# Linear attention with k rotated by tokens, bias rows ahead of the products, a feed forward by batches, and weights loaded a stage sooner

**Profile.** How to read it: one execution, slowest core, us unless ns; L and a number is a source line. 1 busy time by engine, 2 the same in 40 slices (tenths; PEclk the granted TensorE clock), 3 DMA queues, 4 the chain that set the end, 5 groups by cost and what they waited for, 6 DMA issues and landing times. The chain is left out here.

```text
span 2745.9 us, 60937 instructions
## 1 busy us (share of the span) xinstructions
PE 2496.5 (91%) x22102; PEld 1616.5 (59%) x22102; DVE 2259.3 (82%) x4840; ACT 1623.9 (59%) x2742; POOL 1429.5 (52%) x1184
## 2 busy tenths in 40 slices
PE   6699658999997579999999999999999999999996
PEld 3377445777764335666566666666666656665662
DVE  2488546777775689999999999999999999999982
ACT  2133126888873246666666666666666666666662
POOL 0000004777760167666666666666666666666650
PEclk8799868999997699999999999999999999999996
DMA  1000010000000111111111111111111111111110
GB/s 65 4 7 4 8 39 9 24 23 23 23 8 1 54 37 30 31 30 53 42 30 31 53 43 33 30 53 25 46 29 50 30 46 31 30 30 40 35 27 19
DMA packets 45776, 84.31 MB, mean 31 GB/s; under 512 B 13397, under 2 KB 27205, under 8 KB 44360
## 3 DMA queue, kind: packets, MB, share of 16 engines
q1 hardware_dynamic: 45512, 80.76, 10.9%
HBM read 32.50 MB, written 1.05 MB: 12 GB/s over the span
## 5 line engine op out<-in xcount | busy, mean ns | idle before, releaser
L1527 PE MATMUL w_psP<-w_qkv,w_xs 128*128 128x512 f32 x1152 | 606.8, 610 | 41.5 <-DVE w_bb L1652 28.1
L1727 POOL TENSOR_TENSOR w_ab<-w_ab,w_bb 128x512 f32<-128x512 f32 x384 | 486.5, 1275 | 172.4 <-DVE w_bb L1652 172.4
L1732 POOL TENSOR_TENSOR w_ab<-w_ab,w_nrm 128x512 f32<-128x512 f32 x384 | 396.1, 1046 | 112.3 <-DVE w_nrm L67 112.3
L1737 POOL TENSOR_TENSOR w_pb<-w_pb,w_sm 128x768 f32<-128x768 f32 x192 | 282.6, 1472 | 302.5 <-DVE w_sm L1680 302.5
L1592 ACT ACTIVATE w_sq<-w_psP 128x512 f32<-128x512 f32 x384 | 229.4, 597 | 225.9 <-PE w_psP L1527 157.5
L1011 POOL TENSOR_TENSOR e_glo<-e_hg,e_ghi 128x512 fp32r<-128x512 f32 x192 | 272.3, 1449 | 153.9 <-ACT e_ghi L990 153.9
L1651 DVE TENSOR_TENSOR w_ab<-w_psP,w_tabs 128x512 f32<-128x512 f32 x384 | 262.3, 683 | 27.3 <-ACT w_sq L1592 11.7
L1533 PEld LDWEIGHTS w_psT<-tables_all,w_ab 128*128 128x128 f32 x1536 | 179.7, 141 | 169.9 <-issue 117.9
L1620 ACT ACTIVATE w_pT<-w_psA 128x512 f32<-128x512 f32 (+1 forms) x384 | 227.6, 593 | 65.4 <-PE w_psO L1576 44.4
L1652 DVE TENSOR_TENSOR w_bb<-w_psP,w_tabs 128x512 f32<-128x512 f32 x384 | 261.2, 680 | 0.0
L1658 DVE TENSOR_REDUCE w_nrm<-w_sq 128x8 f32<-128x512 f32 x384 | 254.3, 673 | 1.3 <-ACT w_sq L1592 1.3
(11 more groups left out here) (292 smaller groups left out, 5012.3 us busy)
## 6 DMA issues: line engine op xcount, KB each, us to landing
w_v_even<-tables_layer SPq DMA_DIRECT2D x72, 256.0 KB, 3.1
w_qkv<-in_w_qkv SPq DMA_DIRECT2D x6, 1536.0 KB, 7.4
w_v_even<-tables_layer SPq DMA_DIRECT2D x72, 128.0 KB, 3.0
e_raw<-in_w_moe SPq DMA_DIRECT2D x32, 256.0 KB, 2.7
w_v_even<-w_v SPq DMA_DIRECT2D x24, 256.0 KB, 3.2
w_xs<-H SPq DMA_DIRECT2D x168, 32.0 KB, 1.9
w_o<-in_w_o SPq DMA_DIRECT2D x6, 512.0 KB, 3.8
w_xsf<-H SPq DMA_DIRECT2D x24, 128.0 KB, 2.2
```

What stands on the lines that cost most here:

```text
L1527: pe.matmul(psP[u % 2][:, :], xs[:, 128 * k:128 * (k + 1)], w_qkv[:, ds(layer % 2, 1), 512 * at:512 * at + 512], start=True, stop=True).th ...
L1727: pool.tensor_tensor(a, a, bb[:, i % 2, :], ALU.add).then_inc(s["ad"], 1)
L1732: pool.tensor_tensor(a, a, nrm[k // 2][:, 1, 8 * (i % 8):8 * (i % 8) + 8].unsqueeze(2).to_broadcast([128, 8, DH]), ALU.mult).then_inc(s["n ...
L1737: pool.tensor_tensor(p, p, sm[k % 2][:, :].unsqueeze(2).to_broadcast([128, PAIRS, KEYS]), ALU.mult).then_inc(s["pn"], 1)
```

**Timings so far.**

| | us |
|---|---|
| median of 3 runs | 2741.39 |
| lowest and highest | 2740.1, 2742.93 |
| the profiled execution's own time | 2747.67 |
| its span in the trace | 2745.9 |
| convolutions: their first DMA is issued at, their last result begins at | 28.77, 97.02 |
| their first product starts at, having waited for the weights | 32.85, 5.20 |
| linear attention: first DMA issued at, last result begins at | 98.05, 307.71 |
| one step of the same kind in two successive batches (L775) starts at | 175.29, 186.64 |
| feed forward: first DMA issued at, last result begins at | 308.75, 369.29 |

**Task.**

```python
def linear_attention(x, Wq, bq, Wk, bk, Wv, bv, g, bb):
    q = gelu(x @ Wq + bq) + 0.21
    k = gelu(x @ Wk + bk) + 0.21
    v = x @ Wv + bv
    q_r = rope(q)
    k_r = rope(k)
    ...
    kmean = jnp.mean(k, axis=2, keepdims=True)
    z = 1.0 / (jnp.einsum('bhnd,bhmd->bhnm', q, kmean) + 1e-06)
    kv = jnp.einsum('bhnd,bhne->bhde', k_r, v) / n
    out = jnp.einsum('bhnd,bhde->bhne', q_r, kv) * z
    return layernorm(out + x, g, bb)
...
h = layernorm(h + x, ln0_g, ln0_b)
for i in range(Wq.shape[0]):
    h = linear_attention(h, ...)
f = gelu(h @ W1 + b1) @ W2 + b2
return layernorm(f + h, ln2_g, ln2_b)
```

**Patch.** In the linear attention k is rotated by tokens ahead of its product: VectorE writes k times cosine and, from swapped neighbours and a signed table, k times sine, GpSimd adds the two, and one product with v is left. GpSimd also adds up k over the four tiles of tokens before the product for its mean. The sine side of the rotated q uses one product with the rotation matrix, copied out by ScalarE. The bias of k and v enters each bank by one product of 512 columns, ahead of the four products that it is added to. ScalarE takes over the addition of 0.21 to q, that of 1e-6, and the last step of the normalisation. The copies of H in a buffer of its own go. The order of steps is a new list, written out for all layers without a loop. The feed forward works by single batches in a pipeline, in eight banks. The weights of convolutions, linear attention and feed forward are asked for one stage sooner. For that the four stages are nested in one, whose semaphores are freed together at its end.

```diff
+    signed = sin * np.where(np.arange(D) % 2 == 0, -1, 1).astype(np.float32)
+    out["cos_tok"], out["sin_tok"] = by_tile(cos), by_tile(signed)
...
+    row = np.arange(D) % 32
+    out["bias_rows"] = np.stack([-1.0 * ((row == 1) | (row == 2)), -1.0 * (row == 2), 1.0 * (row < 3)], 1)
...
+    def weights(sp):
+        sp.dma_start(w1[:, :, :].rearrange("p k m -> p (k m)"), c.ins["w_conv1"]).then_inc(s_w, 16)
+        sp.dma_start(w2[:, :, :, :].rearrange("p g k m -> p (g k m)"), c.ins["w_conv2"]).then_inc(s_w, 16)
+        sp.dma_start(cols[:, :], c.ins["cols_conv"]).then_inc(s_w, 16)
+
+    with ExitStack() as inner:
+        outer, c.stage = c.stage, inner
+        adaln(c, 0, 0, weights)
+        c.stage = outer
...
-            for pair in range(NB // UN):
-                it = pair * UN
-                for u in range(UN):
-                    for j in range(C):
-                        if u == 0 and j < 2:
-                            wait(pe, s["hh"], it * C)
-                        else:
-                            wait(pe, s["hh"], (it + u) * C + j - 1)
-                        pe.matmul(psC[j % 2][:, :], w1[:, j * D:(j + 1) * D], c.H[:, ds((it + u) * N, N)], start=True,
-                                  stop=True).then_inc(s["c1"], 1)
-                for u in range(UN):
-                    wait(pe, s["hh"], (it + u + 1) * C)
-                    wait(pe, s["ya"], it)
-                    for j in range(C):
-                        last = pe.matmul(psY[u][:, :], w2[:, j, :], hh[u][:, j, :], start=(j == 0), stop=(j == C - 1))
-                    last.then_inc(s["o"], 1)
-                for u in range(UN):
-                    pe.wait_ge(s["y"], it + u + 1)
-                    for t in range(TILES):
-                        tt = slice(128 * t, 128 * t + 128)
-                        last = pe.transpose(psY[u][:, tt], y[u][:, tt], c.ident[:, :])
-                    last.then_inc(s["tr"], 1)
-                for u in range(UN):
-                    pe.wait_ge(s["yn"], it + u + 1)
-                    for t in range(TILES):
-                        last = pe.transpose(psY[u][:, 128 * t:128 * t + 128], yn[u][:, t, :], c.ident[:, :])
-                    last.then_inc(s["back"], 1)
...
+            def hidden(b):
+                for j in range(C):
+                    wait(pe, s["hh"], (b - 1) * C + j + 1)
+                    pe.matmul(psC[j][:, :], w1[:, j * D:(j + 1) * D], c.H[:, bb(b)], start=True, stop=True).then_inc(s["c1"], 1)
+
+            def outputs(b):
+                wait(pe, s["y"], b - 1)
+                for j in range(C):
+                    pe.wait_ge(s["hh"], b * C + j + 1)
+                    last = pe.matmul(psY[b % 2][:, :], w2[:, j, :], hh[b % 2][:, j, :], start=(j == 0), stop=(j == C - 1))
+                last.then_inc(s["o"], 1)
+
+            def by_tokens(b):
+                pe.wait_ge(s["y"], b + 1)
+                wait(pe, s["ya"], b - 1)
+                for t in range(TILES):
+                    tt = slice(128 * t, 128 * t + 128)
+                    last = pe.transpose(psN[b % 2][:, tt], y[b % 2][:, tt], c.ident[:, :])
+                last.then_inc(s["tr"], 1)
+
+            def by_features(b):
+                pe.wait_ge(s["yn"], b + 1)
+                for t in range(TILES):
+                    last = pe.transpose(psN[b % 2][:, 128 * t:128 * t + 128], yn[b % 2][:, t, :], c.ident[:, :])
+                last.then_inc(s["back"], 1)
+            pe.wait_ge(w.sem, 48)
+            hidden(0)
+            for b in range(NB):
+                if b + 1 < NB:
+                    hidden(b + 1)
+                if b:
+                    by_tokens(b - 1)
+                outputs(b)
+                if b:
+                    by_features(b - 1)
+            by_tokens(NB - 1)
+            by_features(NB - 1)
...
+            def normalised(b):
+                act.wait_ge(s["rs"], b + 1)
+                wait(act, s["back"], b - 1)
+                for t in range(TILES):
+                    last = act.activation(yn[b % 2][:, t, :], psN[b % 2][:, 128 * t:128 * t + 128], ACT.Identity,
+                                          bias=rs[b % 2][:, 3, t:t + 1], scale=rs[b % 2][:, 0, t:t + 1])
+                last.then_inc(s["yn"], 1)
...
+                rsqrt(dve, ch, rs[u][:, 0, :], mv[u][:, :, 1], rs[u][:, 1, :], rs[u][:, 2, :], 1e-12, ALU.add,
+                      (halves, guesses))
+                dve.scalar_tensor_tensor(out=rs[u][:, 3, :], in0=mv[u][:, :, 0], scalar=-1.0, in1=rs[u][:, 0, :],
+                                         op0=ALU.mult, op1=ALU.mult).then_inc(s["rs"], 1)
...
+            for b in range(NB):
+                total(b)
+                scales(b)
+                if b:
+                    result(b - 1)
...
+    def loads(sp):
+        for layer in range(LAYERS):
+            sp.dma_start(wqkv[layer][:, :], c.ins["w_qkv0"][layer]).then_inc(s_w[layer], 16)
+            sp.dma_start(bias[32 * layer:32 * layer + 32, :], c.ins["b_kv0"][layer].to_broadcast([32, 4 * D])).then_inc(s_c, 16)
+        sp.dma_start(lcols[:, :, :], c.ins["cols_la"]).then_inc(s_c, 16)
+
+    with ExitStack() as inner:
+        outer, c.stage = c.stage, inner
+        convolutions(c, loads)
+        c.stage = outer
+
+    with ExitStack() as inner:
...
-    ORDER = {
-        "pe": "q0 r3- kv0 t2- o3- x0 a0 kv1 r0 q1 t3- o0 x1 a1 kv2 r1 q2 t0 o1 x2 a2 kv3 r2 q3 t1 o2 a3 x3",
-        "act": "hs0 a123- qg0 kg0 H2- v0 hs1 a120 kg1 v1 qg1 hs2 H3- hs3 a121 kg2 v2 qg2 H0 a122 kg3 qg3 H1 v3",
-        "dve": "n2- kmm3- kvm3- qc0 kc0 y3- n3- kmm0 kvm0 kc1 qc1 y0 n0 kmm1 kvm1 kc2 qc2 y1 n1 kmm2 kvm2 kc3 qc3 y2",
-    }
...
+        ORDER = {
+            "pe": """
+                o3-- q0- t2-- x0- kv1- a0- q1- r0- d0- t3-- o0- a1- x1- kv2- r1- d1- o1- t0- q2- x2- a2- kv3-
+                r2- q3- d2- t1- o2- a3- x3- kv0 r3- d3-""",
+            "act": """
+                na0- zd1- v2- h0- qg2- qp2- kg3- na1- k12- qg3- zd2- h1- v3- qp3- k13- kg0 zd3- v0 na2- h2- qg0
+                v1 kg1 qp0 na3- k10 qg1 zd0 qp1 h3- k11 kg2""",
+            "dve": """
+                qc1- zr0- qs1- yz0- yr0- km1- k01- nb0- rs0- ks2- kc2- zr1- yz1- yr1- nb1- k02- km2- rs1- qc2-
+                qs2- ks3- kc3- zr2- qc3- qs3- yz2- yr2- km3- k03- nb2- rs2- kc0 zr3- ks0 yz3- yr3- nb3- qs0 rs3-
+                k00 km0 qc0 kc1 ks1""",
+            "pool": """
+                ku2- kr2- ku3- kr3- ku0 kr0 ku1 kr1""",
+        }
+
+        def layers(name, step):
+
+            words = [(word.rstrip("-"), word.count("-")) for word in ORDER[name].split()]
+            for i in range(LAYERS + max(late for _, late in words)):
+                for word, late in words:
+                    if 0 <= i - late < LAYERS:
+                        b = int(word[-1])
+                        step(word[:-1], b, (i - late) * NB + b, i - late)
...
+                        for j in range(2):
+                            pe.matmul(psK[u][:, j, :], ones[rows, :], bias3[rows, :], start=True, stop=False,
+                                      skip_group_check=True)
+                        for t in range(TILES):
+                            last = pe.matmul(psK[u][:, t // 2, (t % 2) * 256:(t % 2 + 1) * 256],
+                                             c.H[:, b * N + t * 128:b * N + (t + 1) * 128], wqkv[layer][:, D:3 * D],
+                                             start=False, stop=True, skip_group_check=True)
...
-                    for t in range(TILES):
-                        last = pe.matmul(psA[u][:, 2 * D:3 * D], kg[u][:, t, :], c.ones_n[:, :],
-                                         start=(t == 0), stop=(t == TILES - 1))
-                    last.then_inc(s["a"], 1)
...
+                        for t in range(TILES):
+                            pe.matmul(psA[u][:, 0:D], kc[u][:, t, :], vv[u][:, t, :], start=(t == 0), stop=(t == TILES - 1))
+                        pe.wait_ge(s["ku"], g + 1)
+                        pe.matmul(psA[u][:, 2 * D:3 * D], ku[u][:, :], c.ones_n[:, :], start=True, stop=True).then_inc(s["a"], 1)
...
+                    elif kind == "r":
+                        pe.wait_ge(s["k0"], g + 1)
+                        pe.wait_ge(s["km"], g + 1)
+                        pe.matmul(psA[u][:, D:2 * D], c.rot[:, :], kvm[u][:, 0, :], start=True, stop=True).then_inc(s["r"], 1)
...
+                    elif kind == "qp":
+                        wait(act, s["d"], g - 1)
+                        act.wait_ge(s["qg"], g + 1)
+                        act.activation(qp[u][:, :], qg[u][:, :], ACT.Identity, bias=c21[:, 0:1]).then_inc(s["qp"], 1)
...
+                    elif kind == "k1":
+                        wait(act, s["o"], g - 1)
+                        act.wait_ge(s["r"], g + 1)
+                        act.activation(kvm[u][:, 1, :], psA[u][:, D:2 * D], ACT.Copy).then_inc(s["k1"], 1)
+                    elif kind == "zd":
+                        wait(act, s["zr"], g - 1)
```

(174 more changed lines are left out.)

419 lines of the change are left out of this document (217 added, 202 removed).

**After the run.** The edit saved 2.2% of the run time.

The changed kernel takes 2680.75 us (median of 4 runs, 2677.35 to 2686.41), against 2742.16 us for the kernel before beside it (median of 4, 2740.1 to 2743.39). The ratio is 0.9779, with a 95% interval from 0.9761 to 0.9797. The predicted 2681 us with a range from 2664 to 2702 holds the time; which terms of its sum held is another matter.

What follows compares the result with a forecast made beforehand. The prediction took TensorE, busy without a gap, to set the linear attention's pace, with VectorE its equal after the change. Terms 39 + 7 - 2 + 13 + 3 = 60 us gave 2681 us, between 2664 and 2702.

Steps and rivals of the forecast that it cites:

- The steady pace of a batch: Linear attention: a batch falls from 11.35 to 8.9 us; sixteen times 2.45 gives 39 us.
- TensorE's share: Linear attention: after products for sine, mean, rotation and bias go, TensorE needs about 8.1 us for a batch.
- VectorE's share: Linear attention: VectorE's instructions fall from about 10.0 to about 8.3 us of a batch, becoming TensorE's equal.
- its allowance for gaps between the two engines: Linear attention: TensorE at 8.1 and VectorE at 8.3 us, so close, leave gaps, hence 8.9 us a batch.
- The chain of hand-overs through GpSimd: Linear attention: new hand-overs between VectorE, GpSimd and ScalarE; the forecast 8.9 us a batch implies they do not hold it.
- The bias rows and the start of the stage: Start of linear attention: TensorE's 11.13 us wait for bias rows falls by about 7 us, with loads done and half the columns.
- A deeper pipeline: Linear attention: filling and draining the pipeline gives some 2 us of the gain back.
- The feed forward from 61 to 48 us: Feed forward: loses the 5.5 us wait for weights and 3.7 us waits for normalised tokens; 13 us less.
- The convolutions 3 us sooner: Convolutions: they start 3 us sooner, counted as 3 us of gain.
- The way to the other side: Linear attention: hand-overs or a lower clock hold a batch at 14 us or more, about 2760 us; chance of slower 0.02.

**Why the prediction was right, and where its terms were off.**

The predicted 2681 us was met by the measured 2680.75 us. The main cause of the gain is the work taken from TensorE in the linear attention, which it had filled without a gap. With TensorE's products put back as repeats, and everything else of the change left in place, a batch went from 9.13 back to 11.49 us and the stage from 158.3 to 196.5 us, against 205.1 us before. So the stage gained 46.8 us, and 38.2 us of that goes with TensorE's work. That a batch fell below 10.0 us also needed the work taken from VectorE, whose instructions filled 10.0 us of a batch before; no run put that work back. In the traces the changed stages gave 63.7 us, where 60 were forecast; the terms:

- **The steady pace of a batch, forecast 8.9 us and 39 us in sum: mis-sized.** The fifteen intervals between the sixteen batches gave 34.8 us (170.0 to 135.2). Of the 4.2 us too many, 2.4 come from taking the saving of a batch sixteen times instead of fifteen. The rest is the pace: 9.13 us over a whole layer of four batches, 9.01 as the mean of the fifteen intervals.
  - TensorE's share was forecast at about 8.1 us and was 8.42 busy (33.69 us in a layer of 34.32) once GpSimd was silent. A part of that is a reading: the four products of k and v with their biases were put at 3.4 us by four equal pairs, and took 3.26 by their starts, so less could be saved.
  - VectorE's share was the larger miss. Its instructions were forecast to fill 8.3 us of a batch, by durations from a stage in which GpSimd was idle. With GpSimd's sums left out they filled 8.1 us (68.65 us of eight batches, less 4.1 us of waits), and a batch took 8.58 us. Beside the sums they filled 9.0 us (73.03 us less 0.8), and so set the pace: the products of q and k with the tables took 949, 983 and 824 ns instead of 671 to 686.
  - The forecast 8.9 us came near because its allowance for gaps between the two engines was larger than the 8.58 us without GpSimd's sums show, and so covered a part of this stretching by luck. The step that failed is to price an instruction by a row from another neighbourhood, without asking which engine now runs beside it.
- **The chain of hand-overs through GpSimd fits beside the other batches, implied by the forecast pace: right.** TensorE waited 0.5 us in eight batches for GpSimd's sum, 0.3 us at a time and not several.
- **The bias rows and the start of the stage, 7 us less: right.** It was 6.7 us less. From the stage's first load to its first product it went from 10.06 (98.05 to 108.11) to 3.33 us (97.45 to 100.78).
- **A deeper pipeline gives 2 us back in filling and draining: wrong in sign.** From the stage's first product to the first reciprocal it took 22.1 us before and 13.7 after, 8.4 us less; draining took 0.9 us more. The new order begins with k and v of the first batch, whose chain is the longest, while the old one began with q. The mean granted clock over this stretch was 0.72 of full speed before, 0.85 after, and 0.74 with the products put back. With TensorE's products put back under the new order this stretch took 19.5 us, so 5.8 of the 8.4 us go with TensorE's work and the clock, and about 2.6 are left for the order. How the 5.8 us divide between work and clock is open.
- **The feed forward from 61 to 48 us: right.** From its first instruction to the next stage's first product it went from 61.6 to 47.7 us, 13.9 us less. With the old feed forward alone put back, wait and stage took 14.6 us more.
- **The convolutions 3 us sooner: half right.** Their first product came 2.2 us sooner, but they then took 1.6 us longer, so the linear attention began 0.6 us sooner. Their length moved between 62.3 and 66.8 us in the five executions of the changed kernel and its variants, by the same products, at mean granted clocks from 0.89 to 0.83. So this term drowns in that.
- **The way to the other side**, a new chain of hand-overs or a lower clock holding a batch at 14 us, did not come: the clock stayed at its full level at 95% TensorE.

So the sum was right by terms whose errors went against each other: 4 us too much for the pace and 2.4 us for the convolutions, 9.5 us too little for filling and draining, 0.9 us too little for the feed forward and 0.3 too much for the start. That the total came so near is luck in part.

**What to carry to other kernels.**

When an engine is busy without a gap, work taken from it is worth its full time only down to the next engine's need; price that next engine by rows taken under the neighbours that it will have. A sum moved to GpSimd that reads SBUF is not free for VectorE: here a 0.90 us saving on TensorE kept 0.21 us, while a sum of two products in one PSUM bank would have cost 3 us in the whole stage. And a whole-kernel time that wanders by 10 us in stages nobody touched can't judge a change of 3 us; the stage's own length in the trace can.

**What the runs showed of the hardware that was not expected.**

**VectorE and GpSimd hold each other up for most of an instruction.** This is the timeline of VectorE and GpSimd of the kernel after.

```profile
150.67 0.69 DVE L878 SCALAR_TENSOR_TENSOR la_qc<-la_qg,tables_layer 128x512 f32<-128x512 f32 x1
150.81 1.69 POOL L948 TENSOR_TENSOR la_kc<-la_kc,la_ks 128x512 f32<-128x512 f32 x1 [1.37 <-DVE la_ks L870]
...
165.86 0.69 DVE L878 SCALAR_TENSOR_TENSOR la_qc<-la_qg,tables_layer 128x512 f32<-128x512 f32 x1
166.41 0.73 POOL L953 TENSOR_TENSOR la_ku<-la_kg 128x256 f32<-128x256 f32 x1 [4.69 <-ACT la_kg L828]
166.47 1.22 DVE L878 SCALAR_TENSOR_TENSOR la_qs<-la_qg,tables_layer 128x512 f32<-128x512 f32 x1
...
169.30 1.27 POOL L948 TENSOR_TENSOR la_kc<-la_kc,la_ks 128x512 f32<-128x512 f32 x1 [1.30 <-DVE la_kc L864]
169.61 1.52 DVE L878 SCALAR_TENSOR_TENSOR la_qc<-la_qg,tables_layer 128x512 f32<-128x512 f32 x1
171.05 0.68 DVE L878 SCALAR_TENSOR_TENSOR la_qs<-la_qg,tables_layer 128x512 f32<-128x512 f32 x1
```

GpSimd's sum runs from 169.30 to 170.57. VectorE's product beside it begins at 169.61, takes 1.52 us and ends 0.56 us after the sum, where one of 0.68 us that began with the sum's end would end 0.68 us after it. The product at 166.47 ends 0.55 us after GpSimd's instruction in the same way. It goes the other way too: GpSimd's sum at 150.81 begins while a product of VectorE runs (150.67 to 151.36) and takes 1.69 us instead of 1.27. The Trainium skill, "SBUF — State Buffer", section "Who interferes with whom", says that a VectorE instruction with two SBUF inputs contends with a GpSimd instruction that reads SBUF, that contention for the shared ports is an exclusive lock, and that a VectorE instruction with at most one SBUF input, outside the modes that use two ports, does not contend. The trace agrees: the products with tables (two SBUF inputs) went from 671 to 949 ns on average, single ones to 1.52 us, the overlaps above look like one engine waiting for the other, and the add with one operand in PSUM stayed at 688 ns.

**The granted clock of an untouched stage differs from one execution to the next.** The causal attention was the same code in all six profiled executions, and these are its windows, from its first product to the next stage's (before; after; with the old feed forward):

```profile
836.66:934.19 97.53, 78.54 (x274) 46.45 (x275) 54.65 (x116) 32.61 (x66) 0.00 (x0) 0.68 0.00 1
```

```profile
772.39:860.18 87.79, 68.19 (x275) 40.70 (x275) 54.45 (x116) 32.82 (x66) 0.00 (x0) 0.78 0.00 1
```

```profile
787.49:895.54 108.05, 89.71 (x274) 54.74 (x275) 54.71 (x116) 32.34 (x66) 0.00 (x0) 0.56 0.00 0
```

The instructions are the same, VectorE is busy for 54.5 to 54.7 us in each, and the length goes from 87.8 to 108.1 us as the mean granted clock goes from 0.78 to 0.56 of the full 2.4 GHz. The other three had 91.3 us at 0.74, 97.5 at 0.68 and 102.4 at 0.61. TensorE has idle stretches in this stage, after which its clock falls to the lower of its two levels: in the kernel after it is busy 2.38 of the 5 us from 782.39, and the granted clock is 0.50 in the 5 us behind them. How long it stays there differs: 0.51 of the full clock over 15 us (797.39 to 812.39) in the kernel after, 0.50 over 40 us (802.49 to 842.49) with the old feed forward. The four runs of the changed kernel follow the same line: 2677.35, 2680.41, 2681.09 and 2686.41 us at mean clocks of 0.957, 0.955, 0.952 and 0.949. So 10 of the 70 us between the two profiled executions are no effect of the change, as far as any run here shows, while the medians differ by 61.4 us.
